# One of eight input loads issued from ScalarE's queue instead of SyncE's

## What was changed

The load of chunks 0 and 1 of x leaves SyncE's queue and becomes the first instruction of ScalarE, ahead of its four small loads. SyncE issues `wbr_f`, then x loads 1 to 7, with `wcm_f` still behind load 1.

```diff
         def _(y):
             y.dma_start(wbr_f[:, :], wbr_d[:, :]).then_inc(wbr_in, 16)
             per = KC // NX
-            for q in range(NX):
+            for q in range(1, NX):
                 y.dma_start(x_v[:, per * q:per * (q + 1), :],
                             u_v[:, per * q:per * (q + 1), :]).then_inc(x_in[q], 16)
                 if q == 1:
...
         @blk.scalar
         def _(s):
+            s.dma_start(x_v[:, 0:KC // NX, :], u_v[:, 0:KC // NX, :]).then_inc(x_in[0], 16)
             s.dma_start(dv_sb[:, :], dv_d[:, :]).then_inc(dv_in, 16)
             s.dma_start(af_sb[:, :], af_d[0:1, :].to_broadcast([64, 32])).then_inc(af_in, 16)
             s.dma_start(q0_sb[:, :], wbs_d[:, :]).then_inc(af_in, 16)
```

## The program it belongs to

```python
n = layernorm(x)
state = butterfly(n @ W_b_rank @ W_b_state, A_factors)
x = x + (state @ W_c_rank @ W_c_model + D_vec * n)
n = layernorm(x)
h = silu(n @ Wg.T) * (n @ Wu.T)        # Wg, Wu: [8192, 2048]
x = x + h @ Wd.T                       # Wd: [2048, 8192]
```

## The kernel as it stood

| what | value |
|---|---|
| time, median of 3 runs | 1244.1 us (1243.29 to 1245.24) |
| the profiled execution's own time | 1244.12 us |
| its span on the slowest core | 1242.6 us (cores: 1240.2 to 1242.6) |
| PE busy | 1218.3 us, 98% of the span |
| ACT busy | 780.0 us, 63% |
| DVE busy | 723.3 us, 58% |
| POOL busy | 108.6 us, 9% |
| chain of waits that ended last | PE 96%, DMA 2%, DVE 1%, issue 1% |

### Profiler output for the unedited kernel

How to read it: one execution, slowest core, us unless ns; L and a number is a source line. 1 busy time by engine, 2 the same in 40 slices (tenths; PEclk the granted TensorE clock), 3 DMA queues, 4 the chain that set the end, 5 groups by cost and what they waited for, 6 DMA issues and landing times.

```text
span 1242.6 us, 18959 instructions; the slowest of 8 cores (1240.2 to 1242.6 us)
## 1 busy us (share of the span) xinstructions
PE 1218.3 (98%) x6071; PEld 589.8 (47%) x6112; DVE 723.3 (58%) x1242; ACT 780.0 (63%) x902; POOL 108.6 (9%) x121
## 2 busy tenths in 40 slices
PE   5999999999999999999999999999999999999998
PEld 1434545554444555454444545544444554554443
DVE  6588677673336767774334665675233566566322
ACT  4477666656666665666667566566666656656662
POOL 8400000001110000000111000000111000000111
PEclk9999999999999999999999999999999999999999
DMA  8912323335675333234667111101767111110685
GB/s 283 323 54 77 104 75 86 85 86 109 121 140 123 85 85 103 74 85 97 120 135 137 51 46 40 52 35 54 141 123 141 35 52 46 41 52 34 121 150 102
DMA packets 33775, 121.25 MB, mean 98 GB/s; under 512 B 3936, under 2 KB 4144, under 8 KB 33680
## 3 DMA queue, kind: packets, MB, share of 16 engines
q0 software_dynamic: 11472, 41.24, 21.6%
q1 hardware_dynamic: 21760, 78.65, 18.7%
q10 hardware_dynamic: 448, 0.15, 0.1%
HBM read 69.97 MB, written 50.33 MB: 97 GB/s over the span
## 4 chain that ended last, share of the span: by engine, by line
PE 96%; DMA 2%; DVE 1%; issue 1%; SPq 0%; ACT 0%; DVEq 0%; ACTq 0%
PE bank L757 13%; PE bank L798 13%; PE bank L809 13%; PE bank L835 13%; PE bank L784 13%; PE bank L844 13%; PE bank L729 8%; PE bank L856 4%; PE bank L707 2%; DMA x_sb<-u_in 2%; PE bank L589 1%; PE bank L828 1%; PE bank L697 1%; PE bank L699 1%; PE bank L602 0%
## 5 line engine op out<-in xcount | busy, mean ns | idle before, releaser
L943 ACT ACTIVATE w<-raw,n 128x2048 f16<-128x2048 uint8 x188 | 376.9, 2006 | 0.0
L1357 DVE TENSOR_TENSOR ts<-bank,ts 128x512 f32<-128x512 f32 x62 | 42.9, 692 | 214.7 <-PE bank L835 214.7
L968 ACT COPY bank<-bank 128x512 f32<-128x512 f32 x94 | 53.6, 570 | 110.6 <-PE bank L757 110.6
L757 PE MATMUL bank<-xh,w 128*128 128x512 f16 x496 | 117.2, 379 | 0.0
L844 PE MATMUL bank<-xh,w 128*128 128x512 f16 x496 | 117.2, 379 | 0.0
L798 PE MATMUL bank<-xt,w 128*128 128x512 f16 x496 | 117.2, 379 | 0.0
L809 PE MATMUL bank<-xh,w 128*128 128x512 f16 x496 | 117.2, 379 | 0.0
L784 PE MATMUL bank<-xt,w 128*128 128x512 f16 x496 | 117.2, 379 | 0.0
L835 PE MATMUL bank<-xh,w 128*128 128x512 f16 x496 | 117.2, 379 | 0.0
L1243 DVE SCALAR_TENSOR_TENSOR hb<-bank,us_sb,sg_sb 128x512 bf16<-128x512 f32 x35 | 26.0, 750 | 145.2 <-PE bank L809 144.7
L515 POOL DMA_DIRECT2D out_d<-ts x31 | 26.8, 864 | 715.4 <-ACT ts L1024 704.6
(11 more groups left out here) (210 smaller groups left out, 1873.9 us busy)
## 6 DMA issues: line engine op xcount, KB each, us to landing
raw<-w_d SPq DMA_DIRECT2D x96, 512.0 KB, 3.6
out_d<-ts POOLq DMA_DIRECT2D x62, 512.0 KB, 7.9
x_sb<-u_in SPq DMA_DIRECT2D x8, 1024.0 KB, 20.7
out_d<-x_sb SPq DMA_DIRECT2D x16, 512.0 KB, 18.2
xs<-u_in SPq DMA_DIRECT2D x16, 512.0 KB, 4.6
out_d<-xs POOLq DMA_DIRECT2D x16, 512.0 KB, 5.4
sg_sb<-out_d SPq DMA_DIRECT2D x2, 512.0 KB, 6.8
out_d<-sg_sb SPq DMA_DIRECT2D x4, 256.0 KB, 2.4
```

The lines of the kernel that those rows point to most:

```text
L757: mm = t.matmul(BA, wk(n, A11, k), mv(B11, k), start=(k == 0), stop=(k == NP - 1))
L943: s.activation(w_sb[(n + 2) % NW][:, b * WB:(b + 2) * WB], raw_sb[(n + 2) % NR][:, b * WB:(b + 2) * WB], AF.Identity, bias=n128[:, :]).the ...
L968: s.copy(BB, BA).then_inc(bb_seed, 1)
```

## A guess before measuring

It took the start to be bound by the chain from dv_sb through VectorE to TensorE. dv_sb 3.4 us late less 1.28 us absorbed gave 2.1 us, so 1246.2 us, range 1243.7 to 1248.7 us.

## Measured

About level: a run takes 0.48% more time than it did.

The changed kernel takes 1250.14 us (median of 6 runs, 1248.97 to 1251.01) against 1244.1 us: slower by 6.0 us, ratio 1.0048 with a 95% interval of 1.0035 to 1.0061. In the profiled execution (1250.7 us) the cores span 1244.8 to 1249.1 us; before, 1240.2 to 1242.6 us.

A forecast was written before the change was run, and what follows sets the result against it.

The forecast's parts named there:

- dv_sb, and not x, starts the chain: Kernel start: VectorE waited 5.04 us for dv_sb at 7.94 us; x's first chunk, there at 10.82 us, came before wa finished.
- The 1 MB ahead of it is through near 10.7 us, if both queues share evenly: ScalarE's queue at the start: its 1 MB finishes when about 2.1 MB have moved in all, near 10.7 us.
- dv_sb lands at about 11.3 us, 3.4 us late: ScalarE's queue: dv_sb, behind the 1 MB, lands near 11.3 us; the 3.4 us pass through to the matmul of L532.
- A wait of 1.28 us for x behind it absorbs part, the rest goes through to the end: VectorE's wait for x at 24.22 us absorbs 1.28 of 3.4 us; 2.1 us reach the end.
- Earlier loads of the last chunks win nothing: Last chunks, cast at 36.70 us, one multiplied only at 41.11 us: TensorE's order sets the pace, so no gain.
- The late butterfly hides: Butterfly on GpSimd, late at the start: should hide, adding nothing to the time.
- a second queue fills the thin bandwidth from 2 to 6 us: Start, 161 and 148 GB/s: x and dv_sb come about 2 us earlier than reckoned, about 1243.5 us; no separate chance given.

## Review

### Why the prediction was wrong

The main cause: the 8 KB of `dv_sb`, without which no chunk of x can be multiplied, stood behind 1 MB on ScalarE's queue and landed 13.7 us after its issue on the slowest core instead of 6.8, so the first cast of x started at 19.8 us instead of 12.4, and the whole rest of the kernel followed, 6.5 us later at its end. With the loads of the changed kernel and only `dv_sb` put ahead of the 1 MB the kernel took 1245.4 us; with only `dv_sb` moved to the other queue, 1244.8 us; as changed, 1250.1 us; and before, 1244.1 us.

- *dv_sb, and not x, starts the chain.* Right for the changed kernel: VectorE waited 12.45 us for it although the first x was there at 11.04 us. For the kernel before it is only half true. The chain of waits that the profile infers there goes on all 8 cores through a later load of x, which landed at 19.2 to 27.5 us, and on none through `dv_sb`: the first cast had some room.
- *The 1 MB ahead of it is through near 10.7 us, if both queues share evenly.* Right within 0.4 us on the slowest core, 11.04 us; 9.8 to 11.1 us over the cores. Up to 11 us ScalarE's queue had moved 1.05 MB there and SyncE's 1.27 MB. The even share is partly luck: with the 1 MB issued 0.44 us later, behind `dv_sb`, ScalarE's queue had moved 0.54 MB by 9 us and SyncE's 1.36 MB.
- *dv_sb lands at about 11.3 us, 3.4 us late.* This is the step that failed: its direction was right, its size too small. It allowed 0.6 us between the 1 MB and the 8 KB behind it; the traces show VectorE reading `dv_sb` 2.4 to 4.7 us after x had landed, at 15.34 us on the slowest core, 7.4 us later than before. The term should have been 7.4 us and not 3.4. The Trainium skill (DMA: Bandwidth & Descriptors, Queues, rings and completion order) says that each DMA engine takes turns packet by packet between the queues it has work for, and that the increment of a semaphore is written only after all earlier writes of that engine, on any queue. By that rule the 8 KB would not follow the 1 MB at once but be held up by SyncE's megabytes. The traces agree in two ways: from 11 to 15.3 us SyncE's queue moved 1.02 MB and ScalarE's 0.09 MB on the slowest core, and in the kernel before `dv_sb` landed 0.1 to 0.3 us behind the other queue's `wbr_f` on every core. But no run took SyncE's loads away, and where `dv_sb` was the last load of ScalarE's queue, with nothing behind it there, it was read only 1.3 to 2.0 us after the 1 MB had landed. So the cause of the gap is argued and its size stays open; the loads behind `dv_sb` may have a part in it.
- *The slowest core counts.* Overlooked. `dv_sb` was read between 12.35 and 15.81 us over the cores, a spread of 3.5 us, where the forecast had one number for all. The kernel's time is that of the slowest core, and the spans spread too: 1244.8 to 1249.1 us. Before, `dv_sb` was spread by 3.0 us as well, but the spans only by 2.4 us.
- *A wait of 1.28 us for x behind it absorbs part, the rest goes through to the end.* Right in kind, but the terms come out by luck. On the slowest cores the first cast was 7.44 us later, the product with `dv_sb` that follows this wait 5.91 us later (30.74 against 24.83 us), so 1.5 us had been absorbed. About 1.0 us of it was the wait of 1.28 us less the 0.3 us by which the two casts there were longer. The other 0.5 us came from TensorE, which needed 6.41 us instead of 6.94 from its first product to the matmul of L532, as its products fell from 1.01 to 0.59 us a pair earlier in its work. Some 0.7 us were given back up to the first matmul of L697, 6.58 us later, and the span grew by 6.5 us. In the mean of the 8 cores the first cast was 7.5 us later and the span 5.5 us longer, so 2.0 us were absorbed. With the measured lateness the forecast's own sum would be 7.4 - 1.28 = 6.1 us, near the 6.0 us that were measured, but only because these deviations cancel.
- *Earlier loads of the last chunks win nothing.* Right. With `dv_sb` on the other queue VectorE cast the last six chunks without the wait of 1.28 us for x that stood at 36.70 us before, and from the matmul that sums `wcm_f` for the last time (L540 of the kernel before) to L697 it still took 32.41 us on the slowest core, against 32.42 us before.
- *The late butterfly hides.* Right: with its inputs just as late (it began at 17.8 us) but `dv_sb` early, the kernel took 1245.4 us, 4.7 us less than as changed.
- *What could have made it faster: a second queue fills the thin bandwidth from 2 to 6 us.* It did fill it in part, 197 and 240 GB/s instead of 161 and 148, and over the first 10 us 2.09 MB were moved instead of 1.91 (10 us x 209 against 191 GB/s). In the changed kernel the first x landed no earlier for it. With `dv_sb` moved to the other queue x landed at 8.0 to 9.1 us instead of 9.2 to 10.8, and still the time was 1244.8 us: the weight `wbr_f` on SyncE's queue, now issued 0.44 us behind the 1 MB, had become the last input, and the first cast came at 15.0 us on the slowest core, not earlier than the 12.4 us of before. From 10 us on the bytes were moved at about the same rate; only their order changed. The Trainium skill says so as well (DMA: Bandwidth & Descriptors, Issuing engines are not separate DMA queues): loads issued from different engines run on the same DMA engines and interleave. The rates from 10 to 20 and from 20 to 30 us agree with it: 310 and 344 GB/s before, 296 and 347 after.

### What to carry to other kernels

Here a second queue gave no bandwidth once the first was busy; it only decided who waited. List the inputs of the first dependent step (here a small vector, a weight and a chunk of data), and put each where nothing large is ahead of it: a load of 8 KB behind 1 MB came 7 us late, and the same 1 MB behind 0.14 MB of small loads, issued 2.7 us later, itself landed 9.6 us later on the slowest core. Reckon the landing of a small load behind a large one not from the bytes alone but with some microseconds on top, and on the worst core, not the typical one.

### What the runs showed of the hardware

- A fraction of a microsecond between the first large loads of two queues decides much. The 1 MB of x on ScalarE's queue landed 7.9 us after its issue when `wbr_f` was issued on SyncE's queue 0.44 us behind it, 9.9 us after it when both were issued together at 1.07 us, 13.7 us after it when it was itself issued 0.44 us later, and 16.8 us after it when issued at 3.73 us (slowest cores).
- The queues did not always share evenly. Up to 9 us ScalarE's had moved 0.94 MB and SyncE's 0.84 MB in the changed kernel, but 0.54 against 1.36 MB where the 1 MB was issued 0.44 us later, and 1.07 against 0.45 MB where `wbr_f` was (slowest cores).
- Loads of one queue can land in another order than they were issued: in the changed kernel `af_sb` was issued 0.5 us behind `dv_sb` on ScalarE's queue and landed 1.0 us before it (slowest core).
- The time from issue to landing of the same 8 KB load varies over the cores of one execution: 3.8 to 6.8 us with nothing ahead of it on ScalarE's queue, 10.7 to 14.1 us behind the 1 MB. Ahead of `wbr_f` on SyncE's queue it took 1.7 to 2.5 us.
- The casts of VectorE, 0.70 us in the median on the slowest core before, took 1.36 us in the median and up to 2.32 us in the changed kernel from 38 us on, where GpSimd converts weights from SBUF at the same time; before, the casts were done before GpSimd began. Rows of after, core 3, first the instructions of line 1058 in that stretch (ns, min/median/max), then GpSimd in the timeline:

```profile
L1058 DVE CAST xln<-x_sb x6: 677/1360/2317, 38.3 to 45.4; 128x1024 bf16<-128x1024 f32 x6
```

```profile
40.73 6.28 POOL L495 TENSOR_SCALAR w<-raw 128x1024 f16<-128x1024 uint8 x2
...
42.49 0.59 PE L602 MATMUL bank<-xln,wa 128*128 128x512 bf16 x2 [0.63 <-DVE xln L1058]
```

  With `dv_sb` on the other queue the six casts were done as the conversion began. They took 0.68 us each, 3.69 us in all instead of 7.83, and the first two instructions of the conversion 5.52 us instead of 6.28 (slowest core; the last four casts, then the conversion):

```profile
35.58 2.49 DVE L1058 CAST xln<-x_sb 128x1024 bf16<-128x1024 f32 x4
...
38.02 5.52 POOL L496 TENSOR_SCALAR w<-raw 128x1024 f16<-128x1024 uint8 x2 [4.17 <-DMA raw<-w_d]
```

  TensorE waited 0.63 us for such a long cast in the changed kernel, which accords with the 0.7 us given back. The Trainium skill (SBUF — State Buffer, Who interferes with whom) says that a cast in a two-port mode and GpSimd lock each other out of a shared port for a whole instruction; the lengths seen here agree with it.
